# Own keys' stores ahead of late context parts, and a product of weights behind late maxima, in an eight-core attention block

## The chip, the cores and the metric

The kernel runs on all 8 cores of one Trainium2 chip (two dies of four cores). The time is the device time of the slowest core in microseconds (us). The cores do not talk to each other: each gets the whole input, 128 of the 1024 token rows to finish, and writes 128 rows of the output.

## The reference, cut to what matters

Two blocks follow each other on `x` (1024 tokens x 128), with a context of 6404 rows x 128.

```python
# block L0, 16 heads of 8
h = layer_norm(x) * (1 + scale_msa) + shift_msa
q, k, v = split(h @ qkv_w + qkv_b)
x = x + (mha(q, k, v) @ self_o_w + self_o_b) * gate_msa          # "own": 1024 keys
q = layer_norm(x, g, b) @ q_w + q_b
k, v = split(context @ kv_w + kv_b)
x = x + mha(q, k, v) @ cross_o_w + cross_o_b                      # "cross": 6404 keys
h = layer_norm(x) * (1 + scale_mlp) + shift_mlp
x = x + (gelu(h @ mlp_w1 + b1) @ mlp_w2 + b2) * gate_mlp
# block L1, 16 heads of 8: queries from x, keys and values from the normalised context
q = ada_ln(x) @ Wq + bq
k, v = split(ada_ln(context) @ Wkv + bkv)
return x + mha(q, k, v) @ Wp + bp                                 # "last": 6404 keys
```

`mha` is softmax(q k / sqrt(8)) v per head.

## The kernel before, in words

Each core makes the keys and values of all 1024 tokens and all 6404 context rows itself and attends with its own 128 queries, three times: OWN, CROSS, LAST. Keys are made in chunks of 512: two own chunks, 13 cross chunks, 13 last chunks, numbered on. A chunk's keys are split into three bfloat16 parts (`kp`, a ring of six slots, `STORES = 6`), stored to DRAM (`k_dram`, 384 KB a chunk), and read back in another order into `ring`, four buffers that each hold the keys of one pair of heads. The slot of chunk n is written again by chunk n + 6, so ScalarE waits in `first_part_out` for the store of chunk n (chunk 6 of all, the fifth cross chunk, waits for own chunk 0).

Queues. SyncE (SP) issues nearly all DMAs, in the order of its program: the first loads, the context transposed (`ctx_t`) in four parts (`load_ctx_t(k)`; `CTX_LOADS` says which chunks a part holds: 2, 3, 4 and 4), weights in three parts (the last, `w[:, W_EARLY:]`, 960 KB), the own stores (`store_keys`), then `wait_keys(OWN)`, which waits for both stores to land, then `load_pair(OWN, p)`, six DMAs of 32 KB a pair. GpSimd (POOL) issues the stores of the cross chunks on a queue of its own. Seven cross chunks are made ahead of own attention (`EARLY = 7`), six beside it.

TensorE starts own attention (`attend(OWN)`) behind `w_loaded`, the last weight part, and the first product waits for the six DMAs of pair 0. An attention goes over eight pairs of heads. For each pair the maxima come first: `event(at, e)` makes products of queries with 512 keys (with 1024 for the first pair, p = 0) into one of two bank sets, VectorE reduces them (L763) and frees the set; event e waits on TensorE until event e - 2 is reduced. In cross and last the first pair has 14 such events (e = 0 to 13), one for each half of seven groups of keys. Then the maximum is cut into three parts, turned (L979) and put into the queries, and the batches of four key tiles follow: `scores` (L1012), exponentials on ScalarE (L580), `sum_values` (L1028). Events of the next pair go between the batches. In the batches of the first pair VectorE and TensorE take up to eight events of lead (`AHEAD = 8`, `events_upto`), so that each of the first eight batches has three or four events and each later one two. I call these first batches the ramp. The bank `O_BANK`, which the sums use from the first batch, is also used by the last group of `place_rows` (queries put to their rows), and `q_placed` says that ScalarE has read them.

Of the kernel before, what the change touches and what calls it, by code (L numbers as in the profile page):

```python
# [31 lines left out]
P = 128  # L32
# [12 lines left out]
S_BANK, M_BANK, O_BANK, X_BANK = 0, 4, 6, 7  # L45
VW = 2 * DH + 1
TWO_ONES = float(np.array([0x3F803F80], np.uint32).view(np.float32)[0])
SLOTS = 4
# [5 lines left out]
PLACED = [[0], [1, 2, 3], [4, 5, 6, 7]]  # L54
# [4 lines left out]
CUT = 10 * CHUNK  # L59
HEAD = 2  # L60
HEAD_AT = 4

STEP, NORM_AT, TURN_AT, KEYS_AT, VALUES_AT = 8, 6, 11, 13, 17
TOKEN_SLOT = 2
CTX_LOADS = [0, 2, 5, 9, 13]
# [8 lines left out]
W_FIRST, W_EARLY = W_AT["ada_more"], W_AT["q"]  # L74
# [71 lines left out]
def block_program(nc, a, out):  # L146
    OWN, CROSS, LAST = (Attention(0, "own", TOKENS, OWN_AHEAD, False), Attention(1, "cross", CTX, AHEAD, True),
                        Attention(2, "last", CTX, AHEAD, True))
# [26 lines left out]
    for k, c in enumerate(chunks["last"][:HEAD]):  # L175
        g = HEAD_AT + (TILES + 1) * k
        for t in range(len(c.tiles)):
# [21 lines left out]
    with ExitStack() as ctx:  # L199
        def sb(name, shape, dt=F32):  # L200
            return ctx.enter_context(nc.sbuf_tensor(name, shape, dt))
# [3 lines left out]
        def sem(name):  # L205
            if name not in sems:
                sems[name] = ctx.enter_context(nc.semaphore(name))
            return sems[name]
# [3 lines left out]
        ps = ctx.enter_context(nc.psum_tensor("ps", [P, 8, CHUNK], F32))  # L212
# [38 lines left out]
        w = sb("w", [P, W_BLOCKS, P])  # L251
# [62 lines left out]
        def rows_of(half):  # L314

            return slice(HALF * half, HALF * half + ROWS_USED)
# [19 lines left out]
        def _(sp):  # L336
# [5 lines left out]
            def load_ctx_t(k):  # L342
                r = slice(CHUNK * CTX_LOADS[k], min(CHUNK * CTX_LOADS[k + 1], CTX))
                sp.dma_start(ctx_t[:, r], a["ctx_t"][:, r]).then_inc(sem(f"ctx_t_loaded{k}"), 16)
# [11 lines left out]
            for r in ring:  # L356
                for half in range(2):
                    sp.dma_start(r[HALF * half:HALF * half + PARTS, :].bitcast(F32), a["ones"]).then_inc(sem("ones_loaded"), 16)
            for k in range(2, len(CTX_LOADS) - 1):
                load_ctx_t(k)  # L360

            def load_nat(c):

                sp.wait_ge(sem("normalised"), normed_before(c) - 1)
                s = sem(f"nat_loaded{c.index % 2}")
                sp.dma_start(nat[:, c.index % 2, 0:c.full, :],
                             a["ctx"][:, c.first // P:c.first // P + c.full, :]).then_inc(s, 16)
                if c.rows % P:
                    sp.dma_start(nat[0:c.rows % P, c.index % 2, c.full, :], a["ctx_rest"]).then_inc(s, 16)

            def store_keys(c):
                sp.wait_ge(*split_done(c))
                sp.dma_start(k_dram[c.at.name][:, :, c.first:c.first + c.rows].rearrange("j f n -> f j n"),
                             kp[:, c.index % STORES, :, 0:c.rows]).then_inc(stored(c)[0], 16)

            def load_pair(at, p, first_key=0, end_key=None):
                n = PAIRS * at.index + p
                cols = slice(first_key, end_key or at.keys)
                into = slice(at.ring_at + cols.start, at.ring_at + cols.stop)
                loaded = f"cut_loaded{p}" if end_key else f"pair_loaded{n % SLOTS}"  # L380
                if n >= SLOTS and (at is not CROSS or p >= SLOTS or first_key):

                    old = ATT[(n - SLOTS) // PAIRS]
                    sp.wait_ge(sem(f"{old.name}_scored"), ((n - SLOTS) % PAIRS + 1) * old.per_pair)
                for half in range(2):
                    h = 2 * p + half
                    first = HALF * half + PARTS
                    rows = k_dram[at.name].rearrange("j (d h) n -> (j d) h n", h=HEADS)
                    for s in RUNS:
                        sp.dma_start(ring[n % SLOTS][first:first + 2 * DH, into],  # L390
                                     rows[s * DH:(s + 2) * DH, h, cols]
                                     ).then_inc(sem(loaded), 16)
                        first += 2 * DH

            def wait_keys(at):
                for c in chunks[at.name][-STORES:]:
                    sp.wait_ge(*stored(c))

            sp.dma_start(w[:, W_EARLY:, :], a["w"][:, W_EARLY:, :]).then_inc(sem("w_loaded"), 16)
            for c in chunks["own"]:  # L400
                store_keys(c)

            wait_keys(OWN)
            for p in range(SLOTS):
                load_pair(OWN, p)
            for c in chunks["last"][:HEAD]:
                load_nat(c)
# [17 lines left out]
            for _, load, what in sorted(todo, key=lambda t: t[0]):  # L425
                load(*what)
# [9 lines left out]
        def _(pool):  # L436
# [70 lines left out]
            for _, work, what in sorted(todo, key=lambda t: t[0]):  # L507
                work(*what)
# [5 lines left out]
        def _(act):  # L514
# [38 lines left out]
            def token_rows(at):  # L553
                _, scale, shift, _, _ = TOKEN[at.name]
                act.wait_ge(sem(f"{at.name}_q_turned"), 1)
                nc.scalar.activation(tok_t[:, :], ps[:, X_BANK, 0:P], ACT.Identity, bias=shift, scale=scale
                                     ).then_inc(sem(f"{at.name}_q_in"), 1)
# [352 lines left out]
        def _(pe):  # L910
# [59 lines left out]
            def event(at, e):  # L970
                what, p, chunks, half = at.events[e]
                bank, _ = at.maximum_bank(e)
                if e >= 2:

                    pe.wait_ge(sem(f"{at.name}_max_free"), e - 1)
                if what == "turn":
                    pe.wait_ge(sem(f"{at.name}_max_split"), p + 1)
                    for s in range(2):
                        last = nc.tensor.transpose(ps[HALF * s:HALF * s + PARTS, bank, 0:P // 2].bitcast(BF16),  # L979
                                                   max_parts[:, p % 2, s, :], ident16[:, :])  # L980
                    last.then_inc(sem(f"{at.name}_max_scored"), 1)
                    return
                n = PAIRS * at.index + p
                if chunks[0] == 0 and half == 0:
                    pe.wait_ge(sem(f"pair_loaded{n % SLOTS}"), 16 * 6 * (n // SLOTS + 1))
                    if at is OWN and p == 0:
                        pe.wait_ge(sem("ones_loaded"), 16 * 2 * SLOTS)
                    if at is CROSS and p < SLOTS:
                        pe.wait_ge(sem(f"cut_loaded{p}"), 16 * 6)

                    pe.wait_ge(sem(f"{at.name}_q_placed"), 1 + PLACED.index(next(g for g in PLACED if p in g)))
                    if at is CROSS and p == 0:
                        pe.wait_ge(sem("pads_zeroed"), SLOTS)
                for k, c in enumerate(chunks):
                    c0, width = c * CHUNK, at.chunk_width(c)
                    last = nc.tensor.matmul(ps[:, bank + k, 0:width], queries[at.name][rows_of(half), p, :],  # L996
                                            ring[n % SLOTS][rows_of(half), at.ring_at + c0:at.ring_at + c0 + width],
                                            start=True, stop=True)
                last.then_inc(sem(f"{at.name}_max_scored"), 1)

            def scores(at, g):
                p = g // at.per_pair
                if g % at.per_pair == 0:

                    pe.wait_ge(sem(f"{at.name}_max_free"), at.turn_at[p] + 1)
                if g >= 2:

                    pe.wait_ge(sem(f"{at.name}_exps"), g - 1)
                keys = ring[(PAIRS * at.index + p) % SLOTS]
                for n, t in enumerate(at.batch_tiles(g)):  # L1010
                    for half in range(2):
                        last = nc.tensor.matmul(ps[:, S_BANK + 2 * (g % 2) + half, n * P:(n + 1) * P],  # L1012
                                                keys[rows_of(half), at.ring_at + t * P:at.ring_at + (t + 1) * P],
                                                queries[at.name][rows_of(half), p, :],
                                                start=True, stop=True)
                last.then_inc(sem(f"{at.name}_scored"), 1)
# [128 lines left out]
            for f in range(4):  # L1145
                last = nc.tensor.matmul(ps[:, M_BANK, f * P:(f + 1) * P], weight("mlp1", f), tok_t[:, :],
                                        start=True, stop=True)
# [56 lines left out]
```

## Time and profile before

| | us |
|---|---|
| median of three runs (lowest to highest) | 524.38 (523.02 to 525.78) |
| the profiled execution, its own time | 529.05 |
| its span on the slowest core, core 5 | 527.2 |
| spans of all cores | 514.6 to 527.2 |
| mean granted clock of TensorE, core 5 | 0.856 |
| busy: TensorE, VectorE, ScalarE, GpSimd | 439.7, 378.7, 301.3, 86.0 |

The profiled execution is one run, 1.85 us above its span and 4.7 us above the median of the three. A granted clock of 1.00 is 2.4 GHz and 0.50 is 1.2 GHz. All rows are of core 5 unless a row or its heading names another. "Busy" of TensorE counts the latency of each product, so 90% busy is not 90% of its peak.

### The profile page before, as it was taken

The numbers are of one execution on the slowest core, as the hardware profiler recorded it, in microseconds if no ns is written. First come the engines' busy times: TensorE is split into PE (matmuls) and PEld (weight loads), VectorE is DVE, ScalarE is ACT, GpSimd is POOL, SyncE is SP. The second block draws the span as 40 slices with busy tenths as digits, with TensorE's granted clock in tenths as the row PEclk, the third lists the DMA queues.
The fourth block names the chain that finished last, engine by engine and source line by source line (L and its number), as shares of the span: only waits on it lengthen the run. The fifth ranks groups of instructions, "written<-read, shape, count | busy, mean of one in ns | idle before, by whom it ended". The sixth has DMA issues, their size and how long they took to land.

```text
span 527.2 us, 11190 instructions; the slowest of 8 cores (514.6 to 527.2 us)
## 1 busy us (share of the span) xinstructions
PE 439.7 (83%) x4550; PEld 207.6 (39%) x4550; DVE 378.7 (72%) x905; ACT 301.3 (57%) x377; POOL 86.0 (16%) x111
## 2 busy tenths in 40 slices
PE   5962399736889999999999989566899999999975
PEld 4641144312423444444544443321334444444432
DVE  4554678644977998899999960258769999999910
ACT  1733056611333767677777679320337777677685
POOL 3211045520400221133222221000000000000000
PEclk8895579965855999999999999755559999999999
DMA  7985725993200716454411002991006415600000
GB/s 197 283 201 101 101 61 114 161 191 81 82 15 1 115 52 143 96 101 94 103 52 42 31 31 53 152 168 18 2 1 95 77 33 82 96 2 1 2 1 6
DMA packets 16683, 42.69 MB, mean 81 GB/s; under 512 B 3756, under 2 KB 10032, under 8 KB 14944
## 3 DMA queue, kind: packets, MB, share of 16 engines
q1 hardware_dynamic: 15224, 37.06, 35.7%
q0 software_dynamic: 1408, 4.92, 4.3%
q8 instruction: 36, 0.59, 0.5%
q14 instruction: 15, 0.12, 0.1%
HBM read 31.28 MB, written 10.69 MB: 80 GB/s over the span
## 4 chain that ended last, share of the span: by engine, by line
PE 54%; DVE 25%; DMA 11%; issue 4%; ACT 3%; SPq 1%; POOL 0%; POOLq 0%; ACTq 0%; DVEq 0%
PE ps L1028 19%; DVE max_part L763 17%; PE ps L996 16%; PE ps L1012 9%; DMA own_k_parts<-kp 4%; PE ps L935 4%; DMA cross_k_parts<-kp 3%; ACT probs L580 2%; PE ps L945 2%; DMA keys<-own_k_parts 2%; PE ps L917 2%; DVE xh L692 2%; DMA w<-in_w 2%; SPq L390 1%; PE ps L1039 1%
## 5 line engine op out<-in xcount | busy, mean ns | idle before, releaser
L763 DVE TENSOR_REDUCE max_part<-ps 128x1 f32<-128x512 f32 (+2 forms) x422 | 280.1, 697 | 54.6 <-PE ps L996 50.8
L580 ACT ACTIVATE probs<-ps 128x1024 f32<-128x1024 f32 (+1 forms) x224 | 224.4, 1009 | 127.2 <-PE ps L1012 124.7
L996 PE MATMUL ps<-keys,cross_queries 51*128 51x512 bf16 (+1 forms) x208 | 79.6, 419 | 14.1 <-DVE max_part L763 7.2
L996 PE MATMUL ps<-keys,last_queries 51*128 51x512 bf16 (+1 forms) x208 | 83.0, 438 | 7.5 <-DVE max_part L763 6.6
L1028 PE MATMUL ps<-probs,last_values 128*17 128x256 f32 x816 | 69.4, 408 | 2.2 <-ACT probs L580 1.5
L1028 PE MATMUL ps<-probs,cross_values 128*17 128x256 f32 x816 | 69.6, 408 | 1.6 <-ACT probs L580 1.5
L1012 PE MATMUL ps<-last_queries,keys 51*128 51x128 bf16 x816 | 61.4, 228 | 0.5 <-DVE last_queries L757 0.5
L1012 PE MATMUL ps<-cross_queries,keys 51*128 51x128 bf16 x816 | 61.1, 227 | 0.0
L996 PEld LDWEIGHTS ps<-keys,cross_queries 51*128 51x128 bf16 x208 | 18.6, 95 | 75.4 <-DVE max_part L763 49.5
L1012 PEld LDWEIGHTS ps<-last_queries,keys 51*128 51x128 bf16 x816 | 40.6, 98 | 10.1 <-issue 7.6
L1012 PEld LDWEIGHTS ps<-cross_queries,keys 51*128 51x128 bf16 x816 | 40.5, 98 | 10.0 <-issue 7.3
L996 PEld LDWEIGHTS ps<-keys,last_queries 51*128 51x128 bf16 x208 | 18.7, 96 | 64.6 <-DVE max_part L763 57.5
L462 POOL TENSOR_TENSOR rstd<-mv,minus_half 128x4 f32<-128x4 f32 (+2 forms) x19 | 17.2, 908 | 130.7 <-DVE mv L683 130.7
L480 POOL TENSOR_TENSOR kr<-kf,kp 128x512 f32<-128x512 f32 (+1 forms) x19 | 21.0, 1105 | 92.2 <-ACT kp L537 92.2
L797 DVE TENSOR_REDUCE num<-ps 128x16 f32<-128x64 f32 x24 | 4.2, 214 | 42.7 <-PE ps L1039 42.7
L529 ACT ACTIVATE kf<-ps,cols 128x512 f32<-128x512 f32 (+1 forms) x28 | 18.9, 674 | 18.1 <-PE ps L935 17.8
L537 ACT ACTIVATE kp<-ps,cols 128x512 bf16<-128x512 f32 (+1 forms) x28 | 18.7, 668 | 10.5 <-DMA own_k_parts<-kp 10.5
L692 DVE TENSOR_SCALAR xh<-nat,mv,rstd 128x128 f32<-128x128 f32 (+1 forms) x59 | 24.5, 437 | 0.1
L1028 PEld LDWEIGHTS ps<-probs,last_values 128*17 128x17 f32 x816 | 14.0, 97 | 24.5 <-issue 17.1
L1028 PEld LDWEIGHTS ps<-probs,cross_values 128*17 128x17 f32 x816 | 14.2, 97 | 23.8 <-issue 14.6
L935 PE MATMUL ps<-last_values,w 128*128 128x512 f32 (+1 forms) x26 | 15.5, 682 | 8.9 <-ACT kp L537 8.8
L996 PE MATMUL ps<-keys,own_queries 51*128 51x512 bf16 x32 | 13.0, 468 | 11.8 <-DMA keys<-own_k_parts 8.9
(125 smaller groups left out, 401.6 us busy)
## 6 DMA issues: line engine op xcount, KB each, us to landing
keys<-last_k_parts SPq DMA_DIRECT2D x48, 200.1 KB, 8.2
keys<-cross_k_parts SPq DMA_DIRECT2D x24, 200.1 KB, 7.6
cross_k_parts<-kp POOLq DMA_DIRECT2D x12, 384.0 KB, 9.8
last_k_parts<-kp SPq DMA_DIRECT2D x12, 384.0 KB, 4.1
keys<-cross_k_parts SPq DMA_DIRECT2D x24, 160.0 KB, 12.7
nat<-in_ctx SPq DMA_DIRECT2D x12, 256.0 KB, 3.3
keys<-own_k_parts SPq DMA_DIRECT2D x48, 32.0 KB, 3.6
last_values<-in_ctx_t SPq DMA_DIRECT2D x1, 1024.0 KB, 16.1
```

The costliest lines, as they stand in the source:

```text
L462: nc.gpsimd.tensor_tensor(rstd[:, slot, 0:tiles], mv[:, slot, 0:tiles, 1], minus_half[:, 0:tiles], ALU.pow).then_inc(sem("roots"), 1)
L480: nc.gpsimd.tensor_tensor(kr[:, i, r], kf[:, i, r], parts(0), ALU.subtract).then_inc(sem("pool_split"), 1)
L529: nc.scalar.activation(kf[:, c.index % 2, 0:c.rows], ps[:, banks(c)[1], 0:c.rows], ACT.Identity, bias=KEYS[c.at.name][1])
L537: nc.scalar.activation(kp[:, c.index % STORES, SLOT_OF[0], 0:c.rows], ps[:, banks(c)[1], 0:c.rows], ACT.Identity, bias=KEYS[c.at.name][1]) ...
L580: nc.scalar.activation(probs[:, g % 2, :, 0:n, :].rearrange("p s t q -> p s (t q)"), src, ACT.Exp, scale=SCALE).then_inc(sem(f"{at.name}_e ...
L692: return nc.vector.tensor_scalar(target, source, mv[0:r, slot, t, 0:1], rstd[0:r, slot, t:t + 1], ALU.subtract, ALU.mult)
L763: nc.vector.tensor_reduce(max_part[:, p % 2, half, k:k + 1], src.rearrange("p b n -> p (b n)"), AX_X, ALU.max).then_inc(sem(f"{at.name}_ma ...
L917: last = nc.tensor.transpose(ps[:, banks(c)[0], t * P:t * P + r], xh[0:r, c.index % 2, t, :], ident[0:r, 0:r])
L935: nc.tensor.matmul(ps[:, banks(c)[1], 0:c.rows], KEYS[c.at.name][0], source(c)[:, 0:c.rows], start=True, stop=True).then_inc(sem("keyed"), 1)
L996: last = nc.tensor.matmul(ps[:, bank + k, 0:width], queries[at.name][rows_of(half), p, :], ring[n % SLOTS][rows_of(half), at.ring_at + c0: ...
L1012: last = nc.tensor.matmul(ps[:, S_BANK + 2 * (g % 2) + half, n * P:(n + 1) * P], keys[rows_of(half), at.ring_at + t * P:at.ring_at + (t + ...
L1028: last = nc.tensor.matmul(ps[32 * n:32 * n + VW, O_BANK, 0:2 * P], values[at.name][:, t, p, :], probs[:, g % 2, :, n, :], start=(t < TILES ...
```

## The change

On SP's queue: the own stores go ahead of context parts 2 and 3 and of the last weight part. Part 2 is issued behind the second own store, part 3 behind the loads of pair 0, the last weights behind the loads of pair 1, and pairs 2 and 3 behind them. On TensorE: in the first pair of cross and of last, events 5 to 13 are each followed by one float32 product of two weight blocks, 128x128 with 128x256, into `O_BANK`, whose result nobody reads; the first of them waits until ScalarE has read the placed queries.

```diff
+DENSE_FROM = 5
@@ block.sync
-            for k in range(2, len(CTX_LOADS) - 1):
-                load_ctx_t(k)
...
-            sp.dma_start(w[:, W_EARLY:, :], a["w"][:, W_EARLY:, :]).then_inc(sem("w_loaded"), 16)
             for c in chunks["own"]:
                 store_keys(c)
-
+            load_ctx_t(2)
             wait_keys(OWN)
-            for p in range(SLOTS):
+            load_pair(OWN, 0)
+            load_ctx_t(3)
+            load_pair(OWN, 1)
+            sp.dma_start(w[:, W_EARLY:, :], a["w"][:, W_EARLY:, :]).then_inc(sem("w_loaded"), 16)
+            for p in range(2, SLOTS):
                 load_pair(OWN, p)
@@ block.tensor, def event(at, e)
                 last.then_inc(sem(f"{at.name}_max_scored"), 1)
+                if p == 0 and e >= DENSE_FROM and at is not OWN:
+
+                    pe.wait_ge(sem(f"{at.name}_q_placed"), len(PLACED))
+                    nc.tensor.matmul(ps[:, O_BANK, 0:2 * P], w[:, 0, :],
+                                     w[:, 0:2, :].rearrange("p k n -> p (k n)"), start=True, stop=True)
```

## Rows read from the trace of the kernel before

**Rows 1.** The page: the chain that ended last, shares by line; and one DMA issue.

```profile
PE ps L1028 19%; DVE max_part L763 17%; PE ps L996 16%; PE ps L1012 9%; DMA own_k_parts<-kp 4%; PE ps L935 4%; DMA cross_k_parts<-kp 3%; ACT probs L580 2%; PE ps L945 2%; DMA keys<-own_k_parts 2%; PE ps L917 2%; DVE xh L692 2%; DMA w<-in_w 2%; SPq L390 1%; PE ps L1039 1%
...
last_k_parts<-kp SPq DMA_DIRECT2D x12, 384.0 KB, 4.1
```

**Rows 2.** SP's issues in order of time, start to 60 us: start, duration.

```profile
11.88 1.03 SPq L344 DMA_DIRECT2D last_values<-in_ctx_t  x2
12.96 0.43 SPq L399 DMA_DIRECT2D w<-in_w  x1
19.51 2.17 SPq L373 DMA_DIRECT2D own_k_parts<-kp  x2
44.83 11.75 SPq L390 DMA_DIRECT2D keys<-own_k_parts  x24
```

**Rows 3.** DMA of 0 to 62 us: total, then issues: KB each, median us to landing.

```profile
DMA packets 4392, 11.51 MB, mean 186 GB/s; under 512 B 937, under 2 KB 1961, under 8 KB 4238
...
cross_k_parts<-kp POOLq DMA_DIRECT2D x7, 384.0 KB, 10.3
last_values<-in_ctx_t SPq DMA_DIRECT2D x1, 1024.0 KB, 16.1
w<-in_w SPq DMA_DIRECT2D x1, 960.0 KB, 25.5
...
own_k_parts<-kp SPq DMA_DIRECT2D x2, 384.0 KB, 23.2
```

**Rows 4.** All engines in order of time, with what ended the idle time before.

```profile
42.40 0.69 ACT L537 ACTIVATE kp<-ps,cols 128x512 bf16<-128x512 f32 x1 [9.93 <-DMA own_k_parts<-kp]
...
53.16 1.04 PE L996 MATMUL ps<-keys,own_queries 51*128 51x512 bf16 x4 [6.17 <-DMA keys<-own_k_parts]
...
58.24 0.22 DVE L757 COPY own_queries<-ps 3x128 bf16<-3x128 bf16 x1
...
60.68 0.61 PE L996 MATMUL ps<-keys,own_queries 51*128 51x512 bf16 x2 [2.71 <-DMA keys<-own_k_parts]
```

**Rows 5.** Windows: engine busy times, clock, DMA share, GB/s.

```profile
40.00:42.00 2.00, 0.00 (x0) 0.00 (x0) 0.00 (x0) 0.00 (x0) 0.00 (x0) 0.50 0.15 38
```

**Rows 6.** SP's next issues on core 5, then on core 7.

```profile
65.10 22.90 SPq L390 DMA_DIRECT2D keys<-own_k_parts  x24
```

```profile
54.95 22.25 SPq L390 DMA_DIRECT2D keys<-own_k_parts  x24
```

**Rows 7.** Spans and mean clock of those two cores.

```profile
core 5: 527.2 us, clock 0.856
...
core 7: 514.6 us, clock 0.873
```

**Rows 8.** Windows: PE, PEld, DVE, ACT, POOL busy, clock, DMA share, GB/s.

```profile
130.00:140.00 10.00, 8.07 (x32) 2.83 (x30) 9.71 (x10) 3.93 (x7) 2.92 (x3) 1.00 0.34 104
...
144.00:166.00 22.00, 19.49 (x148) 7.01 (x148) 16.63 (x34) 8.82 (x9) 1.02 (x1) 0.50 0.06 19
166.00:171.00 5.00, 5.00 (x49) 1.83 (x49) 4.05 (x14) 2.33 (x3) 0.00 (x0) 0.53 0.01 3
...
369.00:391.00 22.00, 19.59 (x142) 6.67 (x143) 15.47 (x25) 8.20 (x9) 0.00 (x0) 0.50 0.01 2
391.00:396.00 5.00, 5.00 (x52) 2.05 (x45) 2.94 (x9) 2.05 (x2) 0.00 (x0) 0.50 0.00 0
398.00:420.00 22.00, 21.56 (x286) 9.61 (x279) 20.63 (x40) 15.95 (x19) 0.00 (x0) 1.00 0.55 91
504.00:519.00 15.00, 13.12 (x224) 5.00 (x227) 0.00 (x0) 13.98 (x16) 0.00 (x0) 1.00 0.01 2
```

**Rows 9.** Single groups in order of time: products at 1.2 GHz.

```profile
43.23 2.05 PE L935 MATMUL ps<-last_values,w 128*128 128x512 f32 x2 [8.85 <-ACT kp L537]
...
356.43 2.16 PE L996 MATMUL ps<-keys,last_queries 51*128 51x512 bf16 x4 [1.31 <-DVE max_part L763]
```

**Rows 10.** Groups by form in 348 to 369 us: busy us, mean ns.

```profile
L763 DVE TENSOR_REDUCE max_part<-ps 128x1 f32<-128x1024 f32 x12 | 14.1, 1220 | 3.1 <-PE ps L996 3.1
```

## Prediction

> **What bounds the kernel now.** I read the page first, its chain by lines: most of it is products and reductions, but the own keys' store is 4% of the span (23 us), the longest DMA on it, and the read of the own keys another 2% [rows 1]. Then I took the clock by windows, which is at half speed for longer only in the starts of own, cross and last. The change touches just these places, so I went to each.
>
> The start: SP issues context parts 2 and 3 at 11.9 us and the last weights at 13.0, together 2.9 MB, and the own stores behind them at 19.5 and 21.3 [rows 2]. Those stores need 23.2 us to land, while the cross stores, on GpSimd's queue at the same time, need 10.3 [rows 3]. Two things hang on it. ScalarE stands 9.93 us until 42.40, because chunk 6 wants the slot of own chunk 0, and TensorE and VectorE stand with it [rows 4]. And the reads of the own pairs start only at 44.83 [rows 2], so that the first own product comes at 53.16 and the second pair's at 60.68, behind another wait for its keys [rows 4]. The first pair is through at 58.46 (last row of it starts at 58.24) [rows 4]. The DMA engines are at times nearly unused (share 0.15 at 40 to 42 us) [rows 5].
>
> The ramps: in cross from 144 to 166 us and in last from 369 to 391 the clock is 1.2 GHz, TensorE is busy 89% and VectorE only 16.6 and 15.5 of 22 us. Once the clock is at 2.4 GHz, from 398 on, VectorE is busy 20.6 of 22 us, 94%: the same kind of work is then bound by VectorE [rows 8]. So the slow clock costs time there, though TensorE looks nearly full.
>
> **Part 1, the queue.** Nothing is added or removed; 6 issues change places. The own stores find a queue from which all but the early loads have gone. I bound their landing below by the last chunks' stores of the same size, 4.1 us [rows 1], and above by the 10.3 us of the cross stores [rows 3]; I take 5 to 6, nearer to the empty queue, so the second, issued at 21.3, lands at about 27. Chunk 6 then finds its slot free at 32, and the early chunks, which the wait of 9.93 us held up and which ended at about 49, are done at about 39. Context part 2, issued at 22, needs 16.1 us behind a full queue [rows 3] and is wanted by cross chunk 5 at about 33: covered, with little doubt, because nothing is ahead of it. What is late next: SP waits for the stores until 27, then issues pair 0 (six issues; 24 take 11.75 us [rows 2], so 2.9), part 3 (0.5), pair 1 (2.9), and only then, at about 34, the last weights, which TensorE awaits before the first own product. Queued behind that wait is all of own attention, on all engines; and behind the weights on SP's own queue stand pairs 2 and 3, wanted no earlier than some 10 us into own attention.
>
> When do the weights land? I count bytes. Before, everything up to the own stores was in at 44.8. The same bytes must now come ahead of the weights' end, and with them 12 pair reads (0.38 MB) and two more cross stores (0.77 MB), since those chunks are no longer held up: 1.15 MB more, at about 186 GB/s (the mean of the first 62 us [rows 3]) 6 us. Against that, some 4 us of engines idle around 40 us [rows 5] are filled. That is 47 us. Bounds: no sooner than the early chunks are done (39 to 41); no later than if the issue at 34 took the 25.5 us of before, 59 [rows 3]. I take 47. The first pair then needs its 5.3 us (53.2 to 58.5 [rows 4]), and the second pair's keys are there: second pair at 52.3 instead of 60.7, 8.4 us on core 5. Cores that have less of the second wait gain less, and the metric is the slowest core, so I take **7.5 us**, with 3 and 14 as ends.
>
> The Trainium skill, "DMA: Bandwidth & Descriptors", section "Issuing engines are not separate DMA queues", says that all queues run on the same 16 engines and share them. By that rule the reorder makes no bandwidth and only chooses who waits, so that the weights take over the wait of the stores; taken strictly, with nothing idle to fill, they would land at 51 and the part would gain 3.5 us.
>
> Is a gain at 60 us still there at the end? The cores answer. Core 7 issues its second group of own reads at 54.95, core 5 at 65.10 [rows 6]: 10.2 us apart. Their spans are 12.6 us apart [rows 7], and the other cores lie between in nearly the same order. An early start is carried through whole; no later transfer levels it.
>
> **Part 2, the product.** 18 are added: 9 in cross, 9 in last. The trace has no product of this form; the nearest is L935, float32 128x128 with 128x512, 2.05 us for its two halves at 1.2 GHz [rows 9]. Half the columns are 1.0 us, at 2.4 GHz 0.5. An event's own products take 2.16 / 2 = 1.08 us at 1.2 GHz [rows 9], about 0.6 at 2.4, and VectorE needs 1.22 us an event [rows 10]. At 2.4 GHz the sum 1.1 us is hidden under VectorE. At 1.2 GHz it is 2.0 and not hidden: 0.8 us late for each event until the clock rises. In cross the clock is up when event 5 comes (1.00 from 130 to 140 [rows 8]): cost nothing. In last it is down; TensorE would be full from event 5 on, and I give the rise three events, **2.4 us** lost (0 if it rose at once, 7.2 if never in nine). The wait on the placed queries is for ScalarE work that event 5 finds done or nearly so; nothing is queued there but the event behind it.
>
> What may come back: with VectorE at its 94%, cross's 144 to 171 us would take (16.63 + 4.05) / 0.94 = 22.0 instead of 27, **5.0 us** less; last's 369 to 396 (15.47 + 2.94) / 0.94 = 19.6 instead of 27, **7.4 us** less [rows 8]; I take 7.0 since its tail needs ScalarE too. But the products stop with event 13, and the ramp must hold the clock itself. In cross the clock fell at 140 with TensorE busy 81% of the ten us before; at the end of the kernel it stayed up for 15 us with 87% [rows 8]. The ramp at 2.4 GHz lies between: its products per batch are those of the end plus three events. In cross VectorE also has the statistics of the last chunks there, which spreads the batches and thins TensorE's work. So I take that cross keeps the clock for a batch or so (1 us gained) and last keeps it: 7.0 - 2.4 = 4.6.
>
> **Sum.** 7.5 + 1.0 + 4.6 = 13.1 us. The profiled execution would go from 529.05 to 516; it stood 4.7 above the median of the runs, so of the median 524.4 the change makes about 511.5.
>
> **The rivals.**
> - *Both ramps keep the clock*: 7.5 + 5.0 + 4.6 = 17.1, 507 us. For it: in both, VectorE has the slack. Against: the fall at 81%. The Trainium skill, "TensorE: Matmul & The Clock Gate", Part 1, lets only idleness bring the slow level; by that rule, with the ramp's waits short, this rival would be the forecast. The fall at 140 us without a long gap speaks against reading it so.
> - *No ramp keeps it*: the product only delays last, 7.5 + 1 - 2.4 = 6.1, 518 us. For it: no core's trace has a ramp at 2.4 GHz.
> - *The weights become the wait* (slower than before): they land at 59 as by the row of before. Own attention starts 5.8 us late, the second pair's wait of 2.2 us goes, so 3.6 lost, and with the products' 2.4 in last 530 us. It turns the sign once the weights land later than about 55.4 (60.7 less 5.3). Against it: less lies ahead of them than before.
> - *The reorder gives nothing* (start gain lost to the transfers of 92 to 118 us), only the clock: 524.4 - 5.6 = 519. Rows 6 and 7 speak against it.
>
> **How the numbers follow.** Forecast 0.33, both ramps 0.22, no ramp 0.24, reorder gives nothing 0.08, slower 0.08, and 0.05 for a start gain near 14 us (500 to 505). Something within 0.5% (2.6 us, about what a measurement of this kernel can tell from no change) comes when a start gain at its low end meets no ramp: I take 0.09 for it out of the third and the fourth case, and 0.09 for slower. The range for 8 in 10 goes from both ramps with a better start, 502, to no ramp with a small start gain, 522. The forecast's own range is 507 to 516.
>
> **What would show it.** Own stores landing within 7 us; ScalarE's wait at 42 gone; the weights landing at 45 to 50 and the first own product right behind them, with the second pair's keys there; the own stage 7 to 10 us earlier on the slowest core. Granted clock 1.00 in last about 5 us behind event 5 and through its ramp, with VectorE near 94%; in cross 0.50 again soon after the first batch. I am wrong if the weights land later than 55, if the spans shrink less than the own stage moves, or if last's ramp is at 0.50.

## The result: 1.2% slower, and the profile after

| | us |
|---|---|
| before, median of four runs beside the changed kernel (lowest to highest) | 524.71 (523.02 to 525.78) |
| after, median of four runs (lowest to highest) | 530.8 (528.71 to 534.97) |
| ratio, 95% interval | 1.0117 [1.0075, 1.0158] |
| the profiled execution after: own time, span on its slowest core (core 2) | 534.97, 533.2 |

I forecast 511.5 and gave 0.09 to slower. The profiled execution is the highest of the four, 4.2 us above their median, much as the one before was 4.7 above its own. Medians are over all runs; a ratio leaves out, by rule, runs over 1.5% above the fastest of the same kernel and runs in which one die is over 1% longer at a lower clock, so a few medians stand apart from their ratios. TensorE's line numbers after are one or more higher: the event's products are L997, the added product is L1004, the scores L1018, the sums L1034. All rows are of core 2 unless a fence's sentence names another.

The start, in order of time. First SP's issues (start, duration), then the first own product and what it waited for.

```profile
18.91 2.18 SPq L371 DMA_DIRECT2D own_k_parts<-kp  x2
21.13 0.48 SPq L345 DMA_DIRECT2D last_values<-in_ctx_t  x1
24.87 3.12 SPq L388 DMA_DIRECT2D keys<-own_k_parts  x6
28.03 0.42 SPq L345 DMA_DIRECT2D last_values<-in_ctx_t  x1
28.49 4.18 SPq L388 DMA_DIRECT2D keys<-own_k_parts  x6
32.72 0.50 SPq L404 DMA_DIRECT2D w<-in_w  x1
33.26 7.00 SPq L388 DMA_DIRECT2D keys<-own_k_parts  x12
...
55.52 1.04 PE L997 MATMUL ps<-keys,own_queries 51*128 51x512 bf16 x4 [20.08 <-DMA w<-in_w]
```

And the DMA issues of 0 to 62 us, KB each and median us to landing.

```profile
cross_k_parts<-kp POOLq DMA_DIRECT2D x7, 384.0 KB, 14.1
...
w<-in_w SPq DMA_DIRECT2D x1, 960.0 KB, 22.7
...
own_k_parts<-kp SPq DMA_DIRECT2D x2, 384.0 KB, 4.9
keys<-own_k_parts SPq DMA_DIRECT2D x24, 32.0 KB, 15.4
```

Read beside [rows 2 to 4]: the own stores land in 4.9 us instead of 23.2, and SP reads the own pairs from 24.9 us on instead of 44.8. That is all as foreseen. But TensorE then stands for 20.08 us until 55.52, for the weights issued at 32.72. The wait has changed its name, from the own keys to the weights. On this core it ends 2.4 us later than on the latest core before (53.16, core 5), and 9.4 us later than on this same core before. On core 5, whose rows the forecast was worked from, it ends at 47.00:

```profile
47.00 1.04 PE L997 MATMUL ps<-keys,own_queries 51*128 51x512 bf16 x4 [11.09 <-DMA w<-in_w]
```

The start of last, core 2: two of the nine events that have a product behind them, in order of time.

```profile
357.76 1.22 PE L1004 MATMUL ps<-w 128*128 128x256 f32 x2
358.92 1.03 PE L997 MATMUL ps<-keys,last_queries 51*128 51x512 bf16 x2
359.88 1.22 PE L1004 MATMUL ps<-w 128*128 128x256 f32 x2
361.03 1.03 PE L997 MATMUL ps<-keys,last_queries 51*128 51x512 bf16 x2
```

The windows of the same core (TensorE, its weight loads, VectorE, ScalarE, GpSimd busy, then clock, DMA share, GB/s):

```profile
129.00:143.00 14.00, 12.93 (x57) 6.39 (x55) 11.31 (x17) 4.51 (x7) 5.63 (x6) 1.00 0.17 59
...
145.00:167.00 22.00, 19.85 (x159) 7.00 (x151) 16.90 (x37) 8.26 (x9) 1.02 (x1) 0.51 0.02 7
...
360.00:366.00 6.00, 6.00 (x12) 1.75 (x12) 3.66 (x3) 0.00 (x0) 0.00 (x0) 0.50 0.09 13
...
374.00:396.00 22.00, 19.85 (x152) 7.22 (x148) 14.61 (x23) 8.09 (x8) 0.00 (x0) 0.50 0.01 1
```

In last an event now takes 2.11 us (358.92 to 361.03) instead of VectorE's 1.2 [rows 10]; TensorE is full, 6.00 of 6.00 us, and the clock stays at 1.2 GHz through all nine and through the ramp, on every core. In cross the clock is up while the products run (129 to 143), and falls two us into the ramp, which then looks as before [rows 8]. The products did not raise it there, they kept it: it rose 7 to 10 us behind cross's first product before as after, and then stayed up for 6.8 to 10.2 us before and for 17 to 31 us after, by core. Other cores kept it for longer than core 2. On core 6 of the same execution:

```profile
144.00:160.00 16.00, 12.45 (x152) 5.13 (x151) 15.76 (x35) 8.22 (x9) 1.54 (x2) 1.00 0.08 26
160.00:165.00 5.00, 4.62 (x49) 1.91 (x51) 4.34 (x13) 2.49 (x3) 0.00 (x0) 0.66 0.02 3
```

VectorE is 15.76 of 16 us busy: a ramp at 2.4 GHz is bound by it, as I had argued, and the clock lasted on this core until nearly the end of it; why on this one is not known.

To see where time goes on all cores I took six points from each core's trace: first own product; first product and first scores of cross; end of cross's first pair (SP's next read of keys); and the same of last. The means of eight cores, in us, each from one execution:

| stage | before | after | queue alone | products alone | products in cross | late wait | pairs first |
|---|---|---|---|---|---|---|---|
| start to first own product | 48.8 | 49.9 | 48.6 | 47.1 | 46.3 | 38.0 | 38.1 |
| to cross's first product | 66.7 | 64.7 | 64.3 | 65.2 | 67.5 | 72.3 | 66.5 |
| to cross's first scores | 21.3 | 23.2 | 21.6 | 23.3 | 23.1 | 22.0 | 21.0 |
| to the end of its first pair | 29.4 | 27.0 | 29.4 | 25.9 | 27.2 | 29.3 | 29.2 |
| last: first product to scores | 19.3 | 25.2 | 19.2 | 25.2 | 19.2 | 19.2 | 19.2 |
| to the end of its first pair | 30.0 | 29.9 | 30.0 | 30.1 | 29.8 | 29.7 | 30.0 |

The last five columns are the experiments below. After against before: the start and own stage together gain 0.9 us, cross's events cost 1.9 and its ramp gives 2.4, last's events cost 5.9 and its ramp gives nothing. Two stretches are not in the table, from the end of cross's first pair to last's first product (176.1 us before, 177.0 after) and from the end of last's first pair on (129.8 and 129.6). The first row has chance in it: in the six executions with the queue of before, it is 46.3 to 48.8 us, and the latest core of each is at 49.4 to 53.2, which is core 2, 4 or 5.

### The profile page after: what moved, and what is told of

The parts are those of the page before. It is cut to its first block, busy times and chain, and to the rows that moved or that the text cites. A ratio compares the mean times of both kernels' runs of the same rounds, so it can differ in the third digit from the quotient of the medians.

```text
span 533.2 us, 11262 instructions; the slowest of 8 cores (521.3 to 533.2 us)
## 1 busy us (share of the span) xinstructions
PE 450.9 (85%) x4586; PEld 212.2 (40%) x4586; DVE 379.5 (71%) x905; ACT 301.4 (57%) x377; POOL 86.1 (16%) x111
## 4 chain that ended last, share of the span: by engine, by line
PE 57%; DVE 23%; DMA 9%; issue 4%; ACT 3%; SPq 2%; POOL 0%; POOLq 0%; ACTq 0%; DVEq 0%
PE ps L1034 18%; PE ps L997 17%; DVE max_part L764 15%; PE ps L1018 9%; DMA w<-in_w 6%; PE ps L936 4%; PE ps L1004 3%; ACT probs L581 2%; DMA cross_k_parts<-kp 2%; PE ps L946 2%; PE ps L918 2%; DVE xh L693 2%; SPq L388 2%; DVE max_parts L783 1%; PE ps L1045 1%
## 5 line engine op out<-in xcount | busy, mean ns | idle before, releaser
L764 DVE TENSOR_REDUCE max_part<-ps 128x1 f32<-128x512 f32 (+2 forms) x422 | 280.8, 698 | 67.7 <-PE ps L997 64.3
L997 PE MATMUL ps<-keys,cross_queries 51*128 51x512 bf16 (+1 forms) x208 | 79.1, 417 | 10.5 <-DVE max_part L764 5.6
L997 PE MATMUL ps<-keys,last_queries 51*128 51x512 bf16 (+1 forms) x208 | 82.8, 436 | 4.8 <-DVE max_part L764 4.1
L1034 PE MATMUL ps<-probs,cross_values 128*17 128x256 f32 x816 | 70.0, 410 | 1.4 <-ACT probs L581 1.3
L1034 PE MATMUL ps<-probs,last_values 128*17 128x256 f32 x816 | 69.3, 407 | 2.2 <-ACT probs L581 1.5
L1018 PE MATMUL ps<-last_queries,keys 51*128 51x128 bf16 x816 | 61.2, 227 | 0.6 <-DVE last_queries L758 0.6
L1018 PE MATMUL ps<-cross_queries,keys 51*128 51x128 bf16 x816 | 61.0, 227 | 0.2 <-DVE cross_queries L758 0.2
L997 PEld LDWEIGHTS ps<-keys,cross_queries 51*128 51x128 bf16 x208 | 18.5, 95 | 71.0 <-DVE max_part L764 45.8
L1018 PEld LDWEIGHTS ps<-cross_queries,keys 51*128 51x128 bf16 x816 | 40.2, 98 | 10.7 <-issue 8.1
L1018 PEld LDWEIGHTS ps<-last_queries,keys 51*128 51x128 bf16 x816 | 40.4, 98 | 10.1 <-issue 7.6
L997 PEld LDWEIGHTS ps<-keys,last_queries 51*128 51x128 bf16 x208 | 18.8, 96 | 60.4 <-DVE max_part L764 49.3
L997 PE MATMUL ps<-keys,own_queries 51*128 51x512 bf16 x32 | 13.6, 469 | 22.7 <-DMA w<-in_w 20.1
L530 ACT ACTIVATE kf<-ps,cols 128x512 f32<-128x512 f32 (+1 forms) x28 | 18.9, 674 | 21.4 <-PE ps L936 19.3
L1034 PEld LDWEIGHTS ps<-probs,last_values 128*17 128x17 f32 x816 | 14.0, 97 | 24.5 <-issue 17.1
L1034 PEld LDWEIGHTS ps<-probs,cross_values 128*17 128x17 f32 x816 | 14.2, 97 | 23.4 <-issue 14.5
L485 POOL TENSOR_TENSOR kp<-kr,kp 128x512 bf16<-128x512 f32 (+1 forms) x19 | 21.1, 1108 | 1.5
```

The source lines that it names most:

```text
L485: nc.gpsimd.tensor_tensor(parts(2), kr[:, i, r], parts(1), ALU.subtract).then_inc(split_done(c)[0], 1)
L530: nc.scalar.activation(kf[:, c.index % 2, 0:c.rows], ps[:, banks(c)[1], 0:c.rows], ACT.Identity, bias=KEYS[c.at.name][1])
L764: nc.vector.tensor_reduce(max_part[:, p % 2, half, k:k + 1], src.rearrange("p b n -> p (b n)"), AX_X, ALU.max).then_inc(sem(f"{at.name}_ma ...
L1034: last = nc.tensor.matmul(ps[32 * n:32 * n + VW, O_BANK, 0:2 * P], values[at.name][:, t, p, :], probs[:, g % 2, :, n, :], start=(t < TILES ...
```

## The experiments

Each ratio is against runs of the kernel before on the same chip, made in turn with it, with its 95% interval. "Queue of before" is SP's order of the kernel before.

**Queue alone.**

```diff
-                if p == 0 and e >= DENSE_FROM and at is not OWN:
+                if False and p == 0:
```

> The changed queue without the products. Theory (weights became the wait): in the changed kernel the first own product comes at 46 to 56 us, as before, because it waits for the last weights; so the queue alone gives 0 to 2 us, 522 to 525, and the last stage goes back to 19.3 us between its first product and its first scores. Rival (the queue itself is the loss): 528 or more, with the products harmless. Rival of the prediction as it stood (the queue gains 7.5): 517.

Measured: 525.95 us, ratio 1.0002 [0.9968, 1.0036]. First own products at 43.7 to 54.0 us, and on core 3 TensorE waits 18.1 us for the weights. The reorder is neutral, and the whole loss is the products'.

**Products alone.** The product of the change put into the kernel before.

> The products alone, with the queue of before. Theory: last's start takes 25.2 us instead of 19.3 because the clock never rises there, its ramp gains 0.5, cross loses 1.6 before its scores and gains 1 to 6 in the ramp by core; on the slowest core +4 to +6, 529 to 531. Rival (the queue is the loss): 522 to 526.

Measured: 530.54, ratio 1.0095 [1.0061, 1.0128]. Last's events take 25.2 us on all eight cores, its ramp 30.1, as the theory said.

**Products in cross alone.**

```diff
-                if p == 0 and e >= DENSE_FROM and at is not OWN:
+                if p == 0 and e >= DENSE_FROM and at is CROSS:
```

> The products in cross alone, queue of before. Theory: cross's ramp runs at 2.4 GHz for some batches, at 2.05 us a batch instead of 2.91, on each core for another time; 1 to 3 us gained less 1.6 lost before the scores: 522 to 525. Rival (a product costs wherever it stands): 526 or more.

Measured: 525.66, ratio 0.9989 [0.9956, 1.0022]. The stage before the scores costs 1.8 us on the mean: in the kernel before TensorE was idle for only 2 to 3.2 us of this stage (2.7 of 20.6 on core 5), too little for nine products to lie in. The ramp took 22.9 to 28.7 us by core, for 29.4 before. So the mean core gains half a microsecond, and the time of the slowest does not move.

**Wait moved late.** The changed queue, no products.

```diff
-            pe.wait_ge(sem("w_loaded"), 16)
             pe.wait_ge(sem("sums_zeroed"), 1)
             attend(OWN)
...
                 pe.wait_ge(sem(f"{at.name}_heads_t"), 1)
+                if at is OWN:
+                    pe.wait_ge(sem("w_loaded"), 16)
                 nc.tensor.matmul(ps[:, X_BANK, P:2 * P], heads_t[:, :], weight(OUT[at.name][1]), start=True, stop=True
```

> The changed queue without the products, and TensorE's wait for the last weights moved from ahead of own attention to ahead of the first product that reads them, at own attention's end. Theory: the first own product comes at 38 to 42 us instead of 46 to 56, right behind the early chunks, and the whole program moves: 6 to 10 us faster than the queue alone, 514 to 518. Rival (the DMA engines are the bound, any early start is given back before cross): 522 to 525, with cross starting where it does now.

Measured: 522.07, ratio 0.9929 [0.9897, 0.996]: 3.7 us off the kernel before, and 3.9 off the queue alone, where 6 to 10 were expected. The first own product does come at 36.8 to 38.9. But own attention then stood still. Core 4, in order of time:

```profile
36.80 0.61 PE L997 MATMUL ps<-keys,own_queries 51*128 51x512 bf16 x4 [2.94 <-issue]
...
44.44 1.20 PE L997 MATMUL ps<-keys,own_queries 51*128 51x512 bf16 x2 [0.76 <-DVE max_part L764]
54.77 0.58 PE L997 MATMUL ps<-keys,own_queries 51*128 51x512 bf16 x1 [9.13 <-issue]
```

The 9.13 us ahead of 54.77 are the third pair's keys: their six reads were issued from 32.05 on, right behind the weights (31.48), and took 12.2 to 19.2 us to land; the weights took 15.8.

```profile
DMA to landing us min/median/max: 12.2/14.0/19.2
```

The profile puts the stall down to "issue", which is time that it can't assign. But the slowest of these reads, the last, issued at 35.5, landed at 54.7, where the stall ends. What their place on the queue is worth, the next run tests.

**Own pairs first.** As the run before, and:

```diff
             wait_keys(OWN)
-            load_pair(OWN, 0)
-            load_ctx_t(3)
-            load_pair(OWN, 1)
-            sp.dma_start(w[:, W_EARLY:, :], a["w"][:, W_EARLY:, :]).then_inc(sem("w_loaded"), 16)
-            for p in range(2, SLOTS):
+            for p in range(SLOTS):
                 load_pair(OWN, p)
+            load_ctx_t(3)
             for c in chunks["last"][:HEAD]:
                 load_nat(c)
+            sp.dma_start(w[:, W_EARLY:, :], a["w"][:, W_EARLY:, :]).then_inc(sem("w_loaded"), 16)
```

> The queue with the wait for the last weights at own attention's end, and now all four own pairs ahead of context part 3 and the last weights. In the run before it own attention began at 38 us but stood up to 9 us for the keys of its third pair, which lay behind the weights. Theory (order on the queue is what own attention waits for): that wait goes, cross starts near 104 instead of 110, 4 to 7 us faster than that run: 515 to 518. Rival (the transfers ahead of cross are the bound): cross starts at 110 as there and the time stays at 520 to 523.

Measured: 515.41, ratio 0.9799 [0.9754, 0.9844], **the fastest of the study and 2.0% ahead of the kernel before**; 2.9% less than the changed kernel's 530.8, which was not measured side by side with it. Own attention starts at 38.1 as in the run before and now takes 66.5 us to cross's first product instead of 72.3. The third pair's wait is gone, and the last weights, now issued at 37.7 on core 4, land at 57.3, long before the end of own attention reads them (92.4). The start gives 10.7 us on the mean core, and the span of the mean core is 12.2 shorter (509.1 for 521.3); each is from one execution, and the one before stood above its median, while the ratio says 10.5 us. Two things moved at once here: the own pairs went ahead of context part 3 and of the weights, and the weights also behind two loads for last; which of them counts is not separated. Nor was this order run with the wait left where it was. The chain of the slowest core has 4% DMA, where it was 11% before and 9% after. Before, after, and this run:

```profile
PE 54%; DVE 25%; DMA 11%; issue 4%; ACT 3%; SPq 1%; POOL 0%; POOLq 0%; ACTq 0%; DVEq 0%
PE 57%; DVE 23%; DMA 9%; issue 4%; ACT 3%; SPq 2%; POOL 0%; POOLq 0%; ACTq 0%; DVEq 0%
PE 57%; DVE 28%; issue 5%; DMA 4%; ACT 4%; SPq 1%; POOL 0%; POOLq 0%; ACTq 0%; DVEq 0%
```

**Products in cross's ramp too.** Queue of before, products in cross, and:

```diff
+                if at is CROSS and 0 < g < 10:
+                    nc.tensor.matmul(ps[:, S_BANK + 2 * (g % 2), 0:2 * P], w[:, 0, :],
+                                     w[:, 0:2, :].rearrange("p k n -> p (k n)"), start=True, stop=True)
                 keys = ring[(PAIRS * at.index + p) % SLOTS]
```

(in `scores`; the scores overwrite it.)

> Queue of before, products in cross alone, and besides one product ahead of the scores of each of batches 1 to 9 of cross. Theory (the ramp is too thin to hold the clock): with the added products cross's ramp stays at 2.4 GHz on all cores, from the first scores to the end of pair 0 in 22 to 24 us instead of 29.4 before and 22.8 to 28.7 with the products of the change; 4 to 5 us faster than before: 521. Rival (the clock falls all the same): 29 us and more, since each product then costs a microsecond.

Measured: 526.58, the median of all ten runs, beside 526.56 of the kernel before: no gain. Six cores of the profiled execution kept the clock for the whole ramp and took 25.0 us; two lost it and took 35.5. Core 2, then core 1:

```profile
143.00:168.00 25.00, 24.00 (x256) 9.86 (x255) 22.63 (x59) 15.03 (x18) 3.19 (x4) 1.00 0.37 61
```

```profile
138.00:168.00 30.00, 30.00 (x185) 9.94 (x181) 17.76 (x39) 9.36 (x10) 1.02 (x1) 0.51 0.03 11
```

The theory held on six cores and fell on two, at 10 us a miss. Over the runs the misses decide the time. The ratio is 0.9927 [0.9881, 0.9972], but it leaves out five of the ten runs, those of 528.16 to 532.37, and in each of these one or two cores had a mean clock of 0.856 to 0.868, beside 0.88 to 0.90 on the others: what is left out is the very miss that the run was to test. So 0.9927 is mostly the time without a miss, not the time of the kernel.

**bfloat16 products in last.** Queue of before, products in last alone.

```diff
-                    nc.tensor.matmul(ps[:, O_BANK, 0:2 * P], w[:, 0, :],
-                                     w[:, 0:2, :].rearrange("p k n -> p (k n)"), start=True, stop=True)
+                    for _ in range(2):
+                        nc.tensor.matmul(ps[:, O_BANK, 0:3 * P], qp[:, 0, :],
+                                         qp[:, :, :].rearrange("p j n -> p (j n)"), start=True, stop=True)
```

> Queue of before, products in last alone, each replaced by two bfloat16 products of 128x128 with 128x384 of the placed queries' parts, whose weight loads fit behind the product before. In the changed kernel TensorE took 2.11 us for an event of last, of which its columns are 1.7, and the clock never rose. Theory (the exposed float32 weight loads leave the gaps that keep the clock down): an event takes 1.5 us at first and the clock rises within the nine events; first product to scores 20 to 22 us, and some batches of the ramp at 2.05 us. Rival (products do not raise the clock in this stage at all): 22 us and all of the ramp at 1.2 GHz.

Measured in one execution: events 22.5 us on seven cores and 20.9 on one, ramp 29.8. No rise that lasted: core 1 was at 2.4 GHz for 3.4 us at the first of these products. The time, 530.76, says nothing, as the granted clock of cores 0 to 3 stood at 0.81 in the busy stretches up to 181 us; in last it read 0.50 or 1.00 as elsewhere. Core 0: the clock in one of those stretches, then two events of last, then the stretch that holds most of them.

```profile
66.00:106.00 40.00, 36.20 (x324) 18.04 (x323) 27.67 (x90) 25.08 (x40) 22.28 (x31) 0.81 0.72 129
...
357.33 1.03 PE L997 MATMUL ps<-keys,last_queries 51*128 51x512 bf16 x2
359.05 1.03 PE L997 MATMUL ps<-keys,last_queries 51*128 51x512 bf16 x2
...
355.60:368.00 12.40, 12.39 (x30) 2.03 (x30) 9.28 (x10) 0.00 (x0) 0.00 (x0) 0.50 0.25 34
```

An event takes 1.72 us (357.33 to 359.05), where the expectation, with the weight loads hidden, had 1.5. So they were not all hidden, and the gap theory is not confirmed, but not refuted either: this run did not close its gaps.

**Wider products in last.** The float32 product with 512 columns (`w[:, 0:4, :]`), in last alone.

> Queue of before, products in last alone, float32 but 512 columns wide instead of 256: the same weight loads, twice the columns, 2.8 us an event, of which 2.6 are columns. Theory (the share of gaps decides): the clock rises in the nine events, and these then fall to 1.6 us. Rival: it stays at 1.2 GHz, and first product to scores takes 19.3 + 9 x 1.6 = 33 us.

Measured in one execution: 535.71. Three cores rose within 0.8 to 1.6 us of the start of the first of these products, five only during the last of them, after 24 us of products without a pause. Core 2, then core 1:

```profile
350.00:353.00 3.00, 3.00 (x8) 0.66 (x8) 2.01 (x2) 1.88 (x2) 0.00 (x0) 0.58 0.99 128
353.00:365.00 12.00, 11.88 (x30) 3.11 (x28) 9.12 (x13) 0.00 (x0) 0.00 (x0) 1.00 0.56 73
366.00:388.00 22.00, 17.80 (x228) 7.50 (x232) 19.83 (x39) 12.50 (x13) 0.00 (x0) 1.00 0.01 2
```

```profile
345.50:369.80 24.30, 24.30 (x32) 5.37 (x32) 11.39 (x15) 0.95 (x1) 0.00 (x0) 0.50 0.14 21
369.90:373.20 3.30, 2.05 (x28) 0.99 (x30) 2.33 (x6) 1.94 (x2) 0.00 (x0) 1.00 0.02 5
374.00:396.00 22.00, 19.85 (x154) 6.99 (x152) 14.87 (x25) 8.19 (x8) 0.00 (x0) 0.50 0.01 1
```

Core 2 kept it through the whole ramp, which took 21.5 us instead of 30, as did core 6; core 7 rose as early and lost it in the ramp. So last's ramp is worth 8.6 us where the clock is kept, more than my 7.0. Since the rise on the three came so early in the first product, this run does not show that the width of the products raised the clock: core 1 of the run before rose at the same place with bfloat16 ones.

**Fastest version with cross's products.**

> The fastest version so far (own pairs first, wait for the last weights at own attention's end) with the products of the change in cross alone. Theory: cross pays 1.8 us before its scores on every core and gets 0.6 to 7 us back in the ramp, a different amount on each core; the slowest core decides, so the time is 514 to 517, no different from that version's 515.4. Rival (the mean over the cores counts): 2 to 3 us faster, 513 and less.

Measured: 515.79, ratio 0.9782 [0.9728, 0.9836], beside 0.9799 without them: no difference. Cross's ramp by core: 21.9 to 29.3 us.

**Fastest version with early products in last.** One product behind every event but the fifth, and three in TensorE's idle time ahead:

```diff
+            for _ in range(2):
+                nc.tensor.matmul(ps[:, O_BANK, 0:2 * P], w[:, 0, :],
+                                 w[:, 0:2, :].rearrange("p k n -> p (k n)"), start=True, stop=True)
             token_turn(LAST)
             token_queries(LAST)
+            nc.tensor.matmul(ps[:, O_BANK, 0:2 * P], w[:, 0, :],
+                             w[:, 0:2, :].rearrange("p k n -> p (k n)"), start=True, stop=True)
```

> The fastest version so far with products in last alone: two behind the MLP, one behind the queries' product, and one behind each event but event 4, so that TensorE is full from the first event on and works in its idle time before it. Theory (the clock has to be up before the products can hide): where it rises ahead of event 5 the events take 1.2 us and first product to scores is 20 to 22 us, with part of the ramp at 2.4 GHz; 513 to 517. Rival (no rise, as in the changed kernel): that stretch takes 27 us and more and the time is 522 and more.

Measured: ratio 1.0005 [0.996, 1.0051] to the kernel before, so all that the queue had given is lost. Three cores rose (events 23.5 us, still 4.3 more than without products), kept the clock for 13.7 us and lost it about two us into the ramp; five did not rise within the events (30.0 us). Core 5, then core 4:

```profile
345.00:357.00 12.00, 9.95 (x51) 3.92 (x49) 10.66 (x18) 1.15 (x2) 0.00 (x0) 1.00 0.01 1
357.00:380.00 23.00, 20.71 (x153) 7.12 (x152) 15.62 (x26) 8.01 (x9) 0.00 (x0) 0.50 0.01 1
```

```profile
342.00:366.00 24.00, 23.84 (x62) 8.56 (x60) 13.47 (x15) 2.37 (x3) 0.00 (x0) 0.50 0.39 55
```

## Why the prediction was wrong, by its steps

*The own stores and ScalarE's wait*: right. 4.9 us to land; the wait of 9.93 us is gone, and the early chunks end at 38.5 (their last values at 37.91 on core 2), for 39.

*When the weights land, 47*: this is the first step that failed. On eight cores they landed, and own attention began, at 46.2 to 55.5, 49.9 on the mean; before it began at 45.7 to 53.2, 48.8 on the mean. I set one number for the landing against the start of core 5, the latest of eight before, and so took a spread between cores for a gain. The traces of before had the spread: the cores' first own products lay 7.4 us apart, for the same program. After, core 5 did start at 47.0, the number of the forecast, but that is luck, as another core was the latest, core 2 at 55.5. The case that I had as a rival, the weights become the wait, is what happened, and its turning point at 55.4 was met on the slowest core. Its time, 530 us, lies next to the measured 530.8 by luck too: it had 3.6 us for the start and 2.4 for last, where the runs showed 0 and 5.9. The term of 7.5 us measured 0: queue alone, 1.0002.

The Trainium skill's rule that all queues share the same 16 engines ("DMA: Bandwidth & Descriptors", "Issuing engines are not separate DMA queues"), which I gave 3.5 us, agrees with the traces: the stores took 18 us less and the weights ended no sooner than own attention used to begin.

*That an early start is carried to the end*: right for a gain that is still there at cross. With own pairs first the first own product moves by 10.7 us, cross's first product by 10.9 and the mean span by 12.2. With the late wait alone the first own product moves by 10.8 us too, but the stalls behind it leave 5.2 at cross's first product and 5.0 in the mean span. The lever was there, in two parts: TensorE's wait for weights that nothing reads until own attention's end, one line from the change, which gave 3.7 us, and the order of pairs and weights, which gave 6.7 more. I had named that wait and all that stands behind it, and did not ask whether anything read the weights where TensorE waited for them.

*The product's price*: 2.0 us an event at 1.2 GHz was right (2.11). That it is hidden at 2.4 GHz was not, where chunk work shares TensorE: 1.9 us in cross, for 0 (1.8 with products in cross alone).

*The rise in last within three events*: this failed, and it decides the result. I took it from TensorE being full; it was full for 17 us, but for one pause of 0.2 us, and no core rose. Price 5.9 us instead of 2.4, near the 7.2 that I had as the end of the bound, and with no clock there is no 7.0 from the ramp. The forecast gave last +4.6, it measured -5.9.

*The ramp of cross*: the sign was right, the size too small in the mean (2.4 us for 1). In the time it is nothing, because 1.9 us go ahead of the scores, which I had at 0, and because the gain differs by core, 0.7 to 6.6 us, and the slowest core counts. That a ramp at 2.4 GHz is bound by VectorE is shown (15.76 of 16 us). The Trainium skill, "TensorE: Matmul & The Clock Gate", Part 1, lets only idleness bring the slow level; the traces do not agree with so plain a reading, as the clock fell in cross's ramp on core 6 with TensorE busy 78% (12.45 of 16 us) and no pause of it over 0.7 us, and stayed in the same kind of work elsewhere with 81% (17.80 of 22).

*No mechanism for a loss of 6 us in last stood among the rivals*: "no ramp keeps it" took the rise at 2.4 us as given. Queue 0 and last -5.9, cross +0.5 make -5.4; measured -6.1.

## What to carry to other kernels

When a transfer is put behind others, look for the wait on it and ask where its data is first read: move the wait there before the order is touched, or the reorder only renames the stall. Where all cores must finish, set a landing time against the spread of all cores, not against the one that happened to be slowest; and a gain that falls to some cores by chance is worth nothing in the time. Work that is there to raise the clock costs time while the clock is slow (5.9 us here), so it can pay only where the clock is up already or surely rises; and even in cross, where it was up, the time did not move.

## What the runs showed of the hardware that I had not expected

A full TensorE did not raise the clock. Events of last, products of 51 rows by turns with 256-wide float32 ones of 128 rows, ran 17 us at 1.2 GHz with no pause over 0.2 us on all 16 core traces that had them (changed kernel, products alone). With bfloat16 ones it was the same for 12 us on seven of eight cores. With 512-wide float32 ones three of eight cores rose at once and five only after 24 us. The same program parts into two outcomes by core, kept or lost, for rises and for ramps alike: 25.0 against 35.5 us, 23.5 against 30.0, 21.5 against 28.8. What decides between them stays open: no run here tells it. It is not the idle time of TensorE that the trace shows, nor the length of the full stretch, as cores with the same of both went both ways.
